# First attention of a four-layer attention/RWKV chain: softmax sums via ScalarE, token loads after the row maxima, packed value outputs, GpSimd after the norms

## What was changed

- "B" moves to ScalarE: it copies the spread sums from PSUM into a new SBUF tile SUMS, VectorE takes the reciprocal from there, and by_values of the next quad waits for the copy.
- load_tokens(b + 2) is issued behind max_rows(4b + 3) instead of ahead of it.
- GpSimd writes its products to AQ, a ring of 8 quads in the padded layout. Four transfers a quad (pack) bring the 16 value rows of each head into AT, which is now 2 groups of 128 rows instead of 4. The output projection waits for these transfers and does 2 matmuls per tile instead of 4 (in the source; each shows as two in the trace).
- Two waits on the norm's outputs (n_hat) hold back GpSimd's work: the weight splits at the start of L3, and the residual sums ahead of the last MLP.

```diff
-BY_ACT = ("RK", "V", "M")
+BY_ACT = ("RK", "V", "M", "B")
...
-    AT = c0(G0 * N, "p (g n) -> p g n", g=G0)
-    OW = c0(G0 * E, "p (g e) -> p g e", g=G0)
+    AQ = c0(8 * T, "p (k n) -> p k n", k=8)
+    AT = c0(CT * N, "p (g n) -> p g n", g=CT)
+    OW = c0(CT * E, "p (g e) -> p g e", g=CT)
...
+    SUMS = [c0(T) for _ in range(2)]
...
+            def pack(q):
+                sp.wait_ge(p_at, q + 1)
+                if q:
+                    sp.wait_ge(ld_at, 64 * q)
+                m, cols = q % 4, slice(q // 4 * T, (q // 4 + 1) * T)
+                for j in range(4):
+                    to = (m % 2) * 4 * D0 + j * D0
+                    sp.dma_start(AT[to:to + D0, m // 2, cols], AQ[R0 * j:R0 * j + D0, q % 8, :]).then_inc(ld_at, 16)
...
-            for b in range(B):
-                max_rows(4 * b + 1)
-                max_rows(4 * b + 2)
-                if b + 2 < B:
-                    sp.wait_ge(p_side, PLACE["V", b + 1, 2] + 1)
-                    load_tokens(b + 2)
-                max_rows(4 * b + 3)
-                if b + 1 < B:
-                    max_rows(4 * b + 4)
+            for q in range(1, QUADS):
+                max_rows(q)
+                if q >= 3:
+                    pack(q - 3)
+                if q % 4 == 3 and q // 4 + 2 < B:
+                    sp.wait_ge(p_side, PLACE["V", q // 4 + 1, 2] + 1)
+                    load_tokens(q // 4 + 2)
             sp.wait_ge(p_side, PLACE["RQ", B - 1, HP0 - 1] + 1)
             sp.dma_start(RWA[:, :], d["rw1"]).then_inc(ld_rw[0], 16)
+            pack(QUADS - 3)
+            pack(QUADS - 2)
             sp.wait_ge(p_st, T_END)
             sp.dma_start(W1_0, d["w1_0"]).then_inc(ld_mlp[0], 16)
+            pack(QUADS - 1)
             sp.dma_start(W2_0, d["w2_0"]).then_inc(ld_mlp[0], 16)
...
-                            pe.wait_ge(side_done["dve"], DONE[PLACE["B", q - 1, 0]][1])
+                            pe.wait_ge(side_done["act"], DONE[PLACE["B", q - 1, 0]][1])
...
-                        pe.wait_ge(p_at, 4 * (i // 2) + 4)
+                        pe.wait_ge(ld_at, 16 * 4 * (4 * (i // 2) + 4))
...
-                    for g in range(G0):
-                        last = mm(PS[:, i % 4, 0:E], AT[:, g, i * P:(i + 1) * P], OW[:, g, :], start=g == 0, stop=g == G0 - 1)
+                    for g in range(CT):
+                        last = mm(PS[:, i % 4, 0:E], AT[:, g, i * P:(i + 1) * P], OW[:, g, :], start=g == 0, stop=g == CT - 1)
...
                 def reciprocal(k):
-                    dve.wait_ge(p_side, k + 1)
+                    dve.wait_ge(p_side_act, DONE[k][1])
                     if q >= 2:
                         dve.wait_ge(p_at, q - 1)
-                    dve.reciprocal(RCP[q % 2], PS[:, 6, T:2 * T]).then_inc(p_side_dve, 1)
+                    dve.reciprocal(RCP[q % 2], SUMS[q % 2]).then_inc(p_rcp, 1)
...
+                    elif kind == "B":
+                        if b >= 2:
+                            act.wait_ge(p_rcp, b - 1)
+                        A(SUMS[b % 2], bank[:, T:2 * T], ACT.Copy).then_inc(p_side_act, 1)
...
                 if a == 0:
                     pool.wait_ge(r_x[1], 2 * NT)
+                    pool.wait_ge(n_hat, 2 * NT)
                     for k in range(2):
                         split_projection(0, 1, 1, k, 5 + k)
...
-                heads = AT[:, q % 4, (q // 4) * T:(q // 4 + 1) * T]
-                pool.wait_ge(p_side_dve, DONE[PLACE["B", q, 0]][1])
+                heads = AQ[:, q % 8, :]
+                if q >= 8:
+                    pool.wait_ge(ld_at, 16 * 4 * (q - 7))
+                pool.wait_ge(p_rcp, q + 1)
                 pool.tensor_tensor(heads, AVE[q % 2], RCP[q % 2], ALU.mult).then_inc(p_mul, 1)
...
                 pool.wait_ge(a_x, 2 * NT)
+                pool.wait_ge(n_hat, 4 * NT)
                 for i in range(NT):
                     ins = pool.tensor_tensor(XR3[:, i, :], X[:, i, :], BROW[:, 2, :], ALU.add)
...
-    a["ow"] = chan(heads(f["L0_xattn_out_w"].T).T)
+    a["ow"] = chan(f["L0_xattn_out_w"])
```

More of the change, by code:

```diff
@@ L279, in build @@
     HTOK = RWA[:, 2 * CT * (KEYS0 + T):2 * CT * (KEYS0 + T) + CT * KEYS0].rearrange("p (c n) -> p c n", c=CT)
-    PICK_RAW = AT.rearrange("p g n -> p (g n)")[:, 0:16 * P]
+    PICK_RAW = AQ.rearrange("p k n -> p (k n)")[:, 0:16 * P]
     cm = Carve()
@@ L418, in build @@
     p_st, p_exp, p_av, p_ave = sem("p_col_scores"), sem("p_exp"), sem("p_av"), sem("p_av_out")
-    p_mul, p_at, ld_max = sem("p_scaled"), sem("p_attn"), sem("ld_max_rows")
+    p_rcp, p_mul, p_at, ld_at, ld_max = sem("p_reciprocal"), sem("p_scaled"), sem("p_attn"), sem("ld_packed"), sem("ld_max_rows")
     side_done = {"act": p_side_act, "dve": p_side_dve}
@@ L1749, in perceiver @@
                     for k in SIDE_AT.get(t, ()):
-                        if SIDE[k][1] in ("C", "RK", "V", "M"):
+                        if SIDE[k][1] in ("C", "RK", "V", "M", "B"):
                             side(k)
```

## What the kernel has to compute

```python
def _L0_xattn_ref(x, latents, attention_mask, q_w, q_b, kv_w, kv_b, out_w, out_b, postnorm_w, mlp_w1, mlp_b1, mlp_w2, mlp_b2):
    B, P, K, H, NH = (4, 256, 32, 256, 16)
    DH = H // NH
    b, p, _ = x.shape                       # here 4, 512, 256
    k_len = latents.shape[1]                # here 256
    residual = latents
    h = jnp.concatenate([x, latents], axis=1)
    q = (latents @ q_w + q_b).reshape(b, k_len, NH, DH)
    kv = (h @ kv_w + kv_b).reshape(b, p + k_len, NH, DH, 2)
    kmat, v = (kv[..., 0], kv[..., 1])
    attn = jnp.einsum('bkhd,bnhd->bhkn', q, kmat) / DH
    full_mask = jnp.concatenate([attention_mask.astype(bool), jnp.ones((b, k_len), bool)], axis=-1)
    attn = jnp.where(full_mask[:, None, None, :], attn, -jnp.inf)
    attn = jax.nn.softmax(attn.astype(jnp.float32), axis=-1).astype(q.dtype)
    attn_out = jnp.einsum('bhkn,bnhd->bkhd', attn, v).reshape(b, k_len, H)
    attn_out = attn_out @ out_w + out_b + residual
    out = rmsnorm(attn_out, postnorm_w)
    out = jax.nn.gelu(out @ mlp_w1 + mlp_b1) @ mlp_w2 + mlp_b2
    return out + residual
# then L1 and L2 (RWKV), then L3:
#   x = res + cross_attention(layer_norm(x), ctx, ...)   (twice)
#   x + mlp(layer_norm(x))
```

## The kernel as it stood

| | |
|---|---|
| Median of 3 runs | 1970.26 us (1969.43 to 1971.28) |
| Profiled execution: time / span | 1970.21 us / 1968.4 us |
| TensorE matmul busy | 1791.2 us (91%) |
| VectorE busy | 1418.1 us (72%) |
| ScalarE busy | 952.0 us (48%) |
| GpSimd busy | 549.7 us (28%) |
| Mean granted clock of TensorE | 0.966 of full speed |
| First attention with its output projection | start to about 329 us of the span |

### Its profile

The page is one execution under the profiler, slowest core; times in us unless marked ns, Lnnn a source line. Parts: engine busy times, 40 slices in busy tenths (PEclk is TensorE's granted clock), DMA queues, the critical chain, the costliest instruction groups (busy, mean ns, idle before and its releaser), DMA issues.

```text
span 1968.4 us, 31038 instructions
## 1 busy us (share of the span) xinstructions
PE 1791.2 (91%) x10160; PEld 1374.7 (70%) x10160; DVE 1418.1 (72%) x3152; ACT 952.0 (48%) x2055; POOL 549.7 (28%) x976
## 2 busy tenths in 40 slices
PE   6988998989887886799999999998999999999969
PEld 4555555634443443589888988896898889888858
DVE  6666772159967686578788887876787878887864
ACT  2544563131333233455555555554555555555542
POOL 3000001003311135043434343431434343434240
PEclk9999999989999998899999999998999999999989
DMA  3000002020200011000000000000000000000000
GB/s 141 6 11 17 1 2 107 14 93 0 86 0 0 0 44 62 14 15 18 21 15 21 8 21 13 21 9 14 9 23 15 21 9 21 19 16 8 24 22 22
DMA packets 18507, 48.42 MB, mean 25 GB/s; under 512 B 2292, under 2 KB 8823, under 8 KB 16631
## 3 DMA queue, kind: packets, MB, share of 16 engines
q1 hardware_dynamic: 18424, 47.34, 7.3%
HBM read 46.22 MB, written 1.05 MB: 24 GB/s over the span
## 4 chain that ended last, share of the span: by engine, by line
PE 51%; DVE 6%; ACT 3%; issue 3%; DVEq 0%; POOL 0%; ACTq 0%
PE psum L968 43%; PE psum L1094 5%; ACT arena L1892 1%; DVE small L1537 1%; DVE a_probs_low L1567 1%; DVE x_by_token L1562 1%; PE psum L632 1%; PE psum L1038 0%; PE psum L1174 0%; DVE small L1549 0%; PE psum L1210 0%; DVE small L1547 0%; PE psum L1059 0%; DVE small L1543 0%; DVE arena L1258 0%
## 5 line engine op out<-in xcount | busy, mean ns | idle before, releaser
L2031 POOL TENSOR_TENSOR arena<-arena,small 128x32 f32<-128x32 f32 x256 | 61.2, 239 | 679.0 <-DVE small L1549 679.0
L1892 ACT ACTIVATE arena<-psum,small 128x512 f32<-128x512 f32 x256 | 175.7, 686 | 111.4 <-DVE small L1543 108.0
L1567 DVE TENSOR_TENSOR a_probs_low<-psum,a_probs_high 128x512 fp32r<-128x512 f32 x256 | 176.1, 689 | 0.5 <-ACT a_probs_high L1901 0.5
L1537 DVE TENSOR_REDUCE small<-psum 128x1 f32<-128x512 f32 x256 | 174.5, 682 | 1.7 <-PE psum L968 1.7
L2032 POOL TENSOR_SCALAR arena<-arena,small 128x480 f32<-128x480 f32 x256 | 170.8, 667 | 0.0
L968 PE MATMUL psum<-a_probs_high,a_values_high 128*128 128x256 f32 x512 | 147.4, 288 | 20.5 <-DVE a_probs_low L1567 14.4
L1762 ACT ACTIVATE a_keys_high<-psum,arena 128x512 fp32r<-128x512 f32 x128 | 88.0, 688 | 154.6 <-PE psum L968 154.6
L2113 POOL TENSOR_TENSOR arena<-arena 128x512 f32<-128x512 f32 x64 | 80.1, 1253 | 286.0 <-DVE arena L1370 217.6
L1094 PE MATMUL psum<-selections,arena 128*128 128x128 f32 x1024 | 153.0, 272 | 0.5 <-POOL arena L2032 0.5
L1901 ACT ACTIVATE a_probs_high<-psum 128x512 fp32r<-128x512 f32 x256 | 151.4, 592 | 1.5
L968 PE MATMUL psum<-a_value_weights_high,ctx_high 128*128 128x256 f32 x512 | 145.5, 284 | 0.0
(11 more groups left out here) (279 smaller groups left out, 5046.8 us busy)
## 6 DMA issues: line engine op xcount, KB each, us to landing
arena<-in_wp SPq DMA_DIRECT2D x32, 257.0 KB, 2.6
arena<-in_w SPq DMA_DIRECT2D x4, 1024.0 KB, 6.1
ctx_by_channel<-in_wqt SPq DMA_DIRECT2D x2, 2048.0 KB, 11.2
ctx_by_channel<-in_wof SPq DMA_DIRECT2D x2, 2048.0 KB, 8.4
arena<-in_wv SPq DMA_DIRECT2D x16, 256.0 KB, 2.7
arena<-in_wo SPq DMA_DIRECT2D x32, 128.0 KB, 2.0
rwkv_weights<-in_rw SPq DMA_DIRECT2D x1, 3040.0 KB, 9.8
arena<-in_rw SPq DMA_DIRECT2D x1, 3040.0 KB, 9.9
```

Source lines behind the costliest of these rows:

```text
L1537: dve.tensor_reduce(small(0, n, p), PS[:, n % 2, :], AX.X, ALU.max).then_inc(a_mx, 1)
L1567: dve.tensor_tensor(PT3[n // 2 % 2][1][:, :, cols], PS[:, T_BANKS[n % 2], :].rearrange("p (k n) -> p k n", k=KT3), PT3[n // 2 % 2][0][:, : ...
L1892: A(P3[:, n % 4, :], PS[:, n % 2, :], ACT.Exp, bias=small(1, n, p), scale=SCALE3, accum_out=small(2, n, p)).then_inc(a_exp, 1)
```

## Timing with the edit

The edit saved 1.4% of the run time.

The changed kernel takes 1944.89 us (median of 4 runs, 1939.14 to 1945.42) against 1970.77 us (median of 4, 1969.43 to 1972.24): ratio 0.9862, 95% interval 0.9842 to 0.9882. The profiled span goes from 1968.4 to 1943.6 us, 24.8 us less.

A forecast was written before the change was run, and what follows sets the result against it. The prediction took TensorE to set the pace in the first attention, its idle time there being what could be won. Terms of 13 + 8 + 4 + 2 = 27 us off 1970 gave 1943 us, range 1936 to 1953 us.

The forecast's parts named there:

- The maxima ahead of the tokens: In the first attention, issuing maxima before tokens removes two stalls and the lower clock after them: 13 of 14.3 us.
- The sums copied by ScalarE: In the first attention, a ScalarE copy ends the value matmuls' wait for the reciprocal: 8 of about 11 us.
- Packed values: In the output projection, half the matmuls save 7 us, a longer tail for the last two tiles returns 3: 4 us.
- GpSimd behind the last norm: At the last norm, scaling takes 2.68 us without GpSimd's sums beside it, not 4.36: 2 us with what precedes it.
- GpSimd's wait at the start of L3: Ahead of L3, it moves splits that were done before the norm's scaling began: worth nothing.

## Review

### Why the prediction was right, and which of its steps missed

The forecast was 1943 us, from a sum of 27 us; the kernel takes 1944.89. Terms of it are judged by marks, that is by distances between the same two instructions in two traces. The main cause is time that TensorE stood idle or ran at the lower clock in the first attention: its 16 quads took 24.9 us less from the first to the last, and the whole profiled span is 24.8 us shorter. Put back one at a time, the order of the loads costs 11.9 us of it and the copy of the sums 12.4. That the total came so near is in part luck: one term was 4.4 us too small, and 5.4 us that no term held were lost elsewhere.

**The maxima ahead of the tokens (forecast 13 us).** Right. With the queue's wait and the token loads put back ahead of the maxima, and nothing else, the quads took 11.9 us more, all in the two quads whose maxima came behind the loads. TensorE waited 7.6 us, and its granted clock fell to a mean of 0.74 over the 13 us around the first stall and 0.87 around the second, that is in part from full speed to half of it (2.4 to 1.2 GHz). In the changed kernel it stayed at 1.00 there. With only that wait ahead of the maxima, and the loads behind them, 1.9 us came back, so the loads in front of the maxima, in issue and landing, make about 10 of the 11.9. Behind the 768 KB of tokens TensorE resumed 3.9 us after the maxima (two transfers of 2 KB) began to be issued, and without them 2.3 us after. The Trainium skill, "DMA: Bandwidth & Descriptors", section "Queues, rings and completion order", says that each transfer engine takes descriptors in the order of the ring; the later landing behind loads on the same queue agrees with that.

**The sums copied by ScalarE (forecast 8 us).** The mechanism was right, the size wrong: the prediction read about 11 us of waiting for the reciprocal and took 8, since part of it might turn into waits for VectorE or ScalarE. With the reciprocal read from PSUM again the quads took 12.4 us more, 0.7 in nearly each and 0.7 to 1.2 in the last ones. Both sides of the estimate were off. Over the whole attention the value matmuls of the kernel before waited like this (us, times, longest):

```profile
PE psum L790 <- DVE arena L1330: 11.0, 12, 1.4
PE psum L790 <- issue: 2.7, 3, 0.9
```

The two rows make 15 waits, one for each quad that follows another, and none of either is left with the copy, so the "issue" row is the same wait: 13.7 us and not 11. What turned into other waits is small: TensorE now waits 1.5 us for VectorE's work on the queries, which it did not between the first and the last quad before. That leaves 12.2 us. What was won is the place of the wait, not the operation: the reciprocal takes 1.75 us from SBUF and 1.75 to 1.76 from PSUM, but the value matmuls now start 0.76 us after it began, not 1.80.

**Packed values (forecast 4 us: 7 saved, 3 given back).** Close. From the last quad to the norm it takes 3.6 us less than before. With the padded projection put back it took 3.2 us more there, and 2.8 more counted from the first quad, since packing also holds back GpSimd's last product by 0.4 us. The last two tiles wait 2.92 us for their packing, and then take 2.95 us, where six took 5.34, since the clock is low again (0.67 over those 3 us). In the median of the kernel this term can't be seen: 1945.20 us with the padded projection against 1944.89.

**GpSimd behind the last norm (forecast 2 us).** Right by the marks: from the scaling to the end it takes 57.46 us, with GpSimd's waits for the norm taken out 59.25. But the slowdown was mostly moved and not removed. The scaling falls from 4.37 to 2.68 us, and the subtraction behind it rises from 2.50 to 4.39, since GpSimd's sums now run beside that. What is won for certain is that TensorE starts the MLP's matmuls 8.1 us after the scaling began instead of 9.0 (8.1 in all five profiled kernels with the waits, 9.0 in both without), and a small VectorE operation ahead of the scaling, which takes 0.17 us instead of 0.75. The rest goes with the granted clock: with the waits the scaling and all behind it took 57.4 to 58.6 us, without them 59.2 and 59.3. The Trainium skill, "SBUF — State Buffer", section "Who interferes with whom", says that VectorE and GpSimd share a port pair, taken by a VectorE operation with two SBUF inputs or in a two-port mode. The subtraction agrees, as both its inputs lie in SBUF. The scaling has one tensor as its input and slowed as well; whether it ran in a two-port mode no run here shows. In the medians this term is not to be seen either (1944.22 without the waits).

**What the sum left out.** The terms by marks give 24.9 + 3.6 + 1.8, some 30.2 us, and 5.4 were lost elsewhere: 1.4 ahead of the first quad, 0.8 in the RWKV layers, 3.2 in L3. None of these is shown to belong to the change. In the RWKV layers five variants that leave them alone took 484.7 to 488.0 us, around the 485.6 before and 486.4 after.

In L3, seven profiled kernels (the one before, the changed one and its five variants) took 1094.0 to 1094.6 us from the first to the last norm four times and 1097.2 to 1099.1 us three times. The shorter group holds two variants with GpSimd's wait at the start of L3, which the prediction put at nothing, and the two kernels without it, so that wait alone does not make the difference; whether it makes the longer time more frequent is open. 2.6 of the changed kernel's 3.2 us lie ahead of the middle norm, and there the two groups differ in when the clock falls. Over the ten us that end 10 us ahead of that norm's scaling it was 0.85 to 0.87 in the three long ones and 1.00 in the four short ones (busy time of PE, PEld, DVE, ACT, POOL, then granted clock, DMA share, GB/s; changed kernel, then the one before):

```profile
1321.00:1331.00 10.00, 7.46 (x49) 6.01 (x48) 4.14 (x8) 3.73 (x7) 0.00 (x0) 0.85 0.00 0
```

```profile
1344.70:1354.70 10.00, 8.13 (x64) 7.32 (x64) 5.25 (x10) 2.78 (x7) 0.00 (x0) 1.00 0.00 0
```

Over 45 us around that norm the mean is 0.81 against 0.85, which I estimate at 45 x 0.04 = 1.8 us of full-speed work. TensorE's listed waits over the 60 us ahead of the norm are the same in both kernels (2.6, 0.8 and 0.7 us), so they do not tell why the clock fell earlier in one. Executions of one program spread as well: the changed kernel had one run at 1939.14 us with a mean clock of 0.971 beside three at 1944.7 to 1945.4 with 0.967 to 0.969. Why a given execution gets the earlier fall is open.

The 1.4 us ahead of the first quad arise mostly in the opening, where TensorE waits for the first loads: its second group of matmuls starts at 13.00 us before and at 14.07 after. In the five variants it starts at 13.4 to 14.8 us, with the first quad at 73.8 to 74.9, the latest with the latest. The variant without the copy (73.83) and three with it (73.8 to 73.9) agree, so it is not the copy.

### What to carry to other kernels

A small transfer that TensorE will need soon should stand ahead of large loads on its queue, even where they are issued at the same moment: here the loads in front of it made 10 of the 11.9 us that two stalls cost, and 4.3 of the 11.9 came after the wait, with the lower clock. Where a matmul waits for a bank that a slow operation reads, a short copy by an engine with room (0.39 us) frees the bank; count the wait in full, "issue" idle of the same matmuls included, and take off only what other engines will make it wait instead (here 13.7 us, less 1.5). Judge terms of 2 or 3 us by distances between marks in the trace, as executions of one program spread by more than that here (1939.14 to 1945.42 us).

### What was not expected of the hardware

- The reciprocal of 128x256 float32 takes the same from PSUM (1.75 to 1.76 us) and from SBUF (1.75 us).
- In the kernel with the loads put back ahead of the maxima, two stalls of nearly equal length (3.8 and 3.9 us) had unlike prices, 6.5 and 5.4 us, with a mean clock of 0.74 and 0.87 around them; with the loads behind the maxima, waits of 0.8 and 0.9 us left the clock at full speed.
- GpSimd's sums of 128x256 slowed a VectorE scaling from 2.68 to 4.37 us and a VectorE subtraction from 2.50 to 4.39 us, whichever ran beside them.
- The clock around one and the same norm fell early (0.85 to 0.87 over the ten us that end 10 us ahead of it) in three profiled kernels and not (1.00) in four; the layer took 1097.2 to 1099.1 and 1094.0 to 1094.6 us.
